# Windowed attention over eight images: projections, values, stacks and output spread over the units of neighbouring images

**Profile.** One profiled execution on the slowest core, in us unless ns is written; L12 is line 12 of the kernel. 1 busy time (PEld: TensorE's weight loads), 2 busy tenths in 40 slices (PEclk: granted clock), 3 DMA queues, 4 the chain that ended last, 5 costly groups with the idle time before them and its releaser, 6 DMA issues. The chain is left out here.

```text
span 5387.0 us, 107828 instructions
## 1 busy us (share of the span) xinstructions
PE 4753.9 (88%) x42040; PEld 3435.8 (64%) x42040; DVE 2615.3 (49%) x3971; ACT 2288.3 (42%) x4033; POOL 621.7 (12%) x756
## 2 busy tenths in 40 slices
PE   4599999999999676999999999999778888888887
PEld 2387887887888544666666666666545555555554
DVE  5634434434434356443544434434356565565565
ACT  4534334334334255332333333333255565555554
POOL 0000000000000000000000000000024353444344
PEclk9799999999999888999999999999889888888898
DMA  4222222222221243121221311312123313331331
GB/s 160 81 65 65 75 66 64 75 69 61 75 65 55 74 171 112 41 90 45 80 74 43 95 54 57 90 45 80 35 71 83 84 35 86 81 77 44 82 75 44
DMA packets 121840, 393.76 MB, mean 73 GB/s; under 512 B 32494, under 2 KB 51422, under 8 KB 117140
## 3 DMA queue, kind: packets, MB, share of 16 engines
q1 hardware_dynamic: 121332, 386.43, 24.4%
HBM read 300.32 MB, written 66.18 MB: 68 GB/s over the span
## 5 line engine op out<-in xcount | busy, mean ns | idle before, releaser
L140 PE MATMUL m_ps_y<-weights,m_hh 128*112 128x512 f16 (+1 forms) x6720 | 1363.8, 360 | 36.0 <-issue 22.0
L140 PE MATMUL l_ps_h<-l_xo,weights 128*128 128x224 f16 (+1 forms) x13824 | 1196.5, 248 | 11.3 <-issue 10.7
L140 PEld LDWEIGHTS l_ps_h<-l_xo,weights 128*128 128x128 f16 x13824 | 1172.3, 98 | 50.6 <-issue 14.8
L140 PEld LDWEIGHTS m_ps_y<-weights,m_hh 128*112 128x112 f16 x6720 | 844.9, 131 | 478.0 <-issue 50.4
L1767 DVE SCALAR_TENSOR_TENSOR a_sm<-a_ring,a_sm 112x392 f16<-112x392 f32 (+9 forms) x1408 | 650.0, 496 | 424.9 <-ACT a_sm L1866 413.6
L1866 ACT ACTIVATE a_sm<-a_ring 112x392 f16<-112x392 f32 (+9 forms) x1408 | 578.6, 450 | 466.7 <-PE a_ring L1952 269.0
L1972 PE MATMUL a_acc<-a_sm,a_v 112*64 112x392 f16 (+7 forms) x6720 | 585.1, 298 | 108.9 <-DVE a_sm L1767 103.4
L1660 POOL TENSOR_TENSOR a_sm<-a_sm,a_mask 112x392 f16<-112x392 f16 (+4 forms) x640 | 505.8, 797 | 741.4 <-DVE a_sm L1767 662.4
L1374 DVE TENSOR_TENSOR m_y<-m_ps_y,m_y 112x512 f16<-112x512 f32 x280 | 178.3, 637 | 795.3 <-ACT m_y L1330 795.3
L1330 ACT ACTIVATE m_y<-m_ps_y 112x512 f16<-112x512 f32 x280 | 154.5, 552 | 908.8 <-PE m_ps_y L140 908.8
L1940 PE MATMUL a_ring<-a_stacks 128*112 128x336 f16 (+11 forms) x1984 | 438.0, 311 | 81.2 <-DVE a_sm L1767 30.3
(11 more groups left out here) (178 smaller groups left out, 3959.2 us busy)
## 6 DMA issues: line engine op xcount, KB each, us to landing
l_cm<-pos_d SPq DMA_DIRECT2D x56, 882.0 KB, 6.0
m_cm<-pos_d SPq DMA_DIRECT2D x56, 882.0 KB, 6.5
a_stacks<-q_d SPq DMA_DIRECT2D x144, 196.0 KB, 7.6
h_d<-l_h SPq DMA_DIRECT2D x56, 448.0 KB, 3.0
o_h<-h_d SPq DMA_DIRECT2D x56, 448.0 KB, 3.7
m_h<-h_d SPq DMA_DIRECT2D x56, 448.0 KB, 3.4
l_row<-pos_d SPq DMA_DIRECT2D x56, 441.0 KB, 7.1
m_row<-pos_d SPq DMA_DIRECT2D x56, 441.0 KB, 7.3
```

The costliest lines, as they stand in the source:

```text
L140: mm = pe.matmul(out, lhs(a), rhs(b), start=start and i == 0, stop=stop and i == 2, skip_group_check=True)
```

**Timings so far.**

| | before |
|---|---|
| time, median of 3 runs | 5381.23 us |
| the profiled execution's own time | 5388.78 us |
| its span | 5387.0 us |
| mean granted TensorE clock | 0.937 |
| TensorE (PE) busy | 4753.9 us, 88% |
| VectorE (DVE) busy | 2615.3 us, 49% |
| ScalarE (ACT) busy | 2288.3 us, 42% |
| GpSimd (POOL) busy | 621.7 us, 12% |

**Task.**

```python
B, C, S, HEADS, WINDOWS = 8, 256, 28, 8, (1, 2, 4)
x = x + deform_convs(gn(x))            # not touched
# attention on gn(x); head size d = 32
q = sigmoid(einsum('bchw,oc->bohw', xn, Wq)); k = sigmoid(... Wk); v = einsum(... Wv)
v = v / maximum(norm(v, over d), 1e-12)
for w in WINDOWS:                      # boxes of 28, 14 and 7 pixels a side around each pixel
    attn = sum over d and over the box of q * k * v;  norm = the same without v
    outs.append(attn / (norm + 1e-6))
x = x + einsum(concat(outs), Wout) + bout
```

**Change tried.** The unit loop gets places in the ring of banks for other work: four output products of the previous image (units 17 to 23), eight halves of q and k of the next image (units 36 to 43) and seven v products of the next image (units 44 to 50). The sums are issued four places after the last scores of their unit (nine for the third window). The stacks are loaded pair by pair, v is scaled pair by pair, and there are four `sm` slots instead of three. The first image, the middle ones and the last are each written out.

```diff
-        RING, SLOTS, MOST_ROWS = 5, 3, 512 // S
+        RING, SLOTS, MOST_ROWS = 5, 4, 512 // S
...
+        Y_AT = [17, 19, 21, 23]
+        QK_AT = list(range(36, 44))
+        V_AT = list(range(44, 44 + NB))
+        others = sorted(Y_AT + QK_AT + V_AT)
+        NQK, NY, PLACES = len(QK_AT), len(Y_AT), NCH + len(others)
...
+        def lag(w):
+            return 2 * RING - 1 if w == MASKED else RING - 1
+        due_at = [[(last_place(u) + lag(w), u) for u in range(NU) if width(w, u)] for w in range(NW)]
...
+            def stack(b, p):            # one pair of heads: nine transfers, its own semaphore
...
+                    wait_both(sp, (k.s_qout, 32 * (b + 1)), (k.s_s, NCH * (b - 1) + chunk_at(PER * (p + 1))))
...
+            def image(b, first, last):  # order of the transfers
+                if not first:
+                    stack(b, 3)
+                    spread(b - 1, 3)
+                spread(b, 0)
+                if not first:
+                    store(b - 1)
+                if not last:
+                    load(b + 1)
+                spread(b, 1)
+                if not last:
+                    store_qk(b + 1, 0)
+                spread(b, 2)
+                if not last:
+                    store_qk(b + 1, 1)
+                    for p in range(PAIRS - 1):
+                        stack(b + 1, p)
...
+        RES_AT, XN_AT, VN_AT, V3_AT = 28, 34, 51, 3
...
+            def image(b, first, last):  # VectorE
                 for u in range(NU):
+                    if u in Y_AT and not first:
+                        y_sum(b - 1, Y_AT.index(u), place_of(u) % RING)
                     for e in range(2):
                         low(b, u, e)
+                    if u == V3_AT + 1:
+                        v_low(b, 3)
...
+                    if u == XN_AT:
+                        norm_of(b + 1)
+                    if u - 1 in QK_AT:
+                        qk_low(b + 1, QK_AT.index(u - 1))
+                    if u == VN_AT:
+                        lengths(b + 1)
+                    if u == VN_AT + 1:
+                        norm_v(b + 1)
+                    if u - VN_AT - 2 in range(PAIRS - 1):
+                        v_low(b + 1, u - VN_AT - 2)
...
+            def image(b, first, last):  # TensorE
                 for u in range(NU):
+                    if u in others:
+                        n = place_of(u)
+                        bank_free(b, n, first, last)
+                        if u in Y_AT and not first:
+                            y_product(b - 1, Y_AT.index(u), n % RING)
+                        if u in QK_AT and not last:
+                            qk_product(b + 1, QK_AT.index(u), n % RING)
+                        if u in V_AT and not last:
+                            v_product(b + 1, V_AT.index(u), n % RING)
+                        gathers(b, n, first)
+                    if u % PER == 0:
+                        pe.wait_ge(s_stack[u // PER], since(144 * (b + 1)))
+                    for e in range(2):
+                        for i in range(len(chunks(u))):
+                            n = place(chunk_at(u, e, i))
+                            bank_free(b, n, first, last)
+                            score(b, u, e, i)
+                            gathers(b, n, first)
```

More of the change, by code:

```diff
@@ L1474, in stage_attention @@
                  for t in (range(NB) if h == 0 else range(NB - 1, -1, -1))]
-        NU = len(units)
+        NU, PER, HALVES = len(units), 2 * NB, 2 * PAIRS
         def rows(w, h, t):
@@ L1481, in rows, with pieces @@
             return lo, max(lo, hi)
+        widths = [[(rows(w, h, t)[1] - rows(w, h, t)[0]) * S for p, h, t in units] for w in range(NW)]
         def width(w, u):
-            lo, hi = rows(w, *units[u][1:])
-            return (hi - lo) * S
+            return widths[w][u]
         def at_slot(w, u):
             return (0, width(0, u), 2 * HALF)[w]
-        def chunks(u):
-            n = (width(0, u) + width(1, u)) // S
+        def pieces(n):
             parts = -(-n // MOST_ROWS)
@@ L1584, in load, with store_qk @@
             def load(b):
-                if not (isinstance(b, int) and b == 0):
+                if not zero(b):
                     wait_both(sp, (k.s_res, b), (k.s_xn, CT * b))
                 sp.dma_start(xb[:, 0].rearrange("p k q -> p (k q)"), x1_d[b]).then_inc(k.s_x, 16)
[L1590 to L1598, removed]
+            def store_qk(b, i):
+                wait_all(sp, (k.s_qlo, NQK * b + NQK // 2 * (i + 1)),
+                         (s_stack[0], 144 * b), (s_stack[1], 144 * b), (s_stack[2], 144 * b),
+                         (s_stack[3], 144 * b))
+                sp.dma_start(qk_d[i].rearrange("m p h q -> p m h q"), qh[:, CT * i:CT * (i + 1)]
+                             ).then_inc(k.s_qout, 16)
+            def stack(b, p):
+                if zero(b):
+                    sp.wait_ge(k.s_qout, since(32))
+                else:
+                    wait_both(sp, (k.s_qout, 32 * (b + 1)), (k.s_s, NCH * (b - 1) + chunk_at(PER * (p + 1))))
                 for i, s, order in ((0, 1, (0, 1, 2)), (0, 2, (0, 1, 2)), (1, 0, (1, 2, 1))):
                     for j, h in enumerate(order):
[L1601 to L1604, removed]
+                        src = qk_d[i, p // 2].rearrange("(a d) h q -> d a h q", d=HD)[
+                            :, 2 * (p % 2):2 * (p % 2) + 2, h, :]
+                        sp.dma_start(stacks[HD * j:HD * (j + 1), s, 2 * p:2 * p + 2, :], src
+                                     ).then_inc(s_stack[p], 16)
             def spread(b, p):
@@ L1636, in _ @@
                          ).then_inc(k.s_const, 16)
[L1637 to L1643, removed]
-            for p in range(PAIRS):
-                spread(B - 1, p)
+            for i in range(2):
+                store_qk(0, i)
+            for p in range(PAIRS):
+                stack(0, p)
+            image(0, True, False)
+            with sp.Fori(1, B - 1) as b:
+                image(b, False, False)
+            image(B - 1, False, True)
+            spread(B - 1, 3)
             store(B - 1)
             sp.wait_ge(k.s_yout, since(16 * B))
[L1649 to L1662, removed]
+        OUT0_AT, OUT1_AT = 35, 8
         @block.gpsimd
@@ L1671, in _, with smallest @@
             pool.wait_ge(k.s_const, since(80))
+            def smallest(b, u, e):
+                p, h, t = units[u]
+                m = width(MASKED, u)
+                if not m:
+                    return
+                lo, _ = rows(MASKED, h, t)
+                of = at_slot(1, u) + (lo - rows(1, h, t)[0]) * S
+                at, into = (lo - (RB * t - low2)) * S, at_slot(MASKED, u)
+                pool.wait_ge(k.s_lo, since(NCH * b + chunk_at(u, e + 1)))
+                if not zero(b) or u >= SLOTS:
+                    pool.wait_ge(k.s_av2, since(freed(b, MASKED, u)))
+                pool.tensor_tensor(sm[:, u % SLOTS, e, :, into:into + m], sm[:, u % SLOTS, e, :, of:of + m],
+                                   mask[:, at:at + m].unsqueeze(1).broadcast_to([BP, 2, m]), ALU.mult
+                                   ).then_inc(k.s_smp, 1)
             def normalised(b, m, i):
@@ L1679, in normalised, with image @@
                                    ).then_inc(k.s_o, 1)
-            with pool.Fori(0, B) as b:
+            def image(b, first):
                 for u in range(NU):
                     for e in range(2):
[L1684 to L1688, removed]
+                        smallest(b, u, e)
+                    if not first and 0 <= u - OUT1_AT < 2 * NW:
+                        normalised(b - 1, 1, u - OUT1_AT)
+                    if 0 <= u - OUT0_AT < 2 * NW:
+                        normalised(b, 0, u - OUT0_AT)
+            image(0, True)
+            with pool.Fori(1, B) as b:
+                image(b, False)
+            for i in range(2 * NW):
+                normalised(B - 1, 1, i)
         NAMES = ("q", "k", "v")
+        RES_AT, XN_AT, VN_AT, V3_AT = 28, 34, 51, 3
         @block.vector
@@ L1729, in norm_of @@
                                       ).then_inc(k.s_xlo, 1)
[L1731 to L1738, removed]
@@ L1740, in norm_v, with qk_low @@
-            def norm_v(b):
[L1741 to L1748, removed]
+            def qk_low(b, j):
+                i, at = j // 2, slice(j % 2 * HALF, (j % 2 + 1) * HALF)
+                dve.wait_ge(k.s_qhi, since(NQK * b + j + 1))
+                dve.tensor_scalar(qh[:, i, 0, at], qh[:, i, 1, at], S_UP, None, ALU.mult
+                                  ).then_inc(k.s_qup, 1)
+                dve.wait_ge(k.s_qup, since(NQK * b + j + 1))
+                dve.scalar_tensor_tensor(qh[:, i, 2, at], qf[:, i % 2, at], S_UP, qh[:, i, 0, at],
+                                         ALU.mult, ALU.subtract).then_inc(k.s_qlo, 1)
@@ new lines, in _, with lengths @@
+            flat = vf[:].rearrange("p t c -> p (t c)")
+            by_head = flat.rearrange("p (h d) -> p h d", d=HD)
```

(263 more changed lines are left out.)

186 lines of the change are left out of this document (62 added, 124 removed).

**After the run.** Change in run time: -3.6%.

The kernel took 5184.83 us (median of four runs, 5183.09 to 5187.09) beside 5377.86 us for the kernel before on the same chip: a ratio of 0.964, 95% interval 0.9623 to 0.9657, or 193 us less. The profiled execution's span fell from 5387.0 to 5185.2 us.

The account below looks back on a forecast made before the run. TensorE was taken to set the pace inside an image but not between two. Six middle images at 150 instead of 180 us, 30 us from the first and 10 from last and start: 220 off 5381, so 5160 us, range 5095 to 5245.

Parts of the forecast that it names:

- The size of TensorE's work: Last image's 112.6 us of TensorE plus projections, values and output at about 25 us make 138 us per middle image.
- What remains beside it: Added 12 us per image for the loop's back edge, VectorE's lumps (lengths of v) and stacks landing just in time.
- The sum over the images: Six middle images save 30 us each, the first 30, the last and the start 10 together: 220 us off 5381.
- the stretch between two images: Between images: no TensorE in 5.3 us of store and 10.6 us of stacking; 14.9 us of output hides only part.
- the later sums: In the unit loop: sums four banks after their scores cover eviction latency; 9.5 us wait ahead of the widest sums.
- the wait for VectorE "inside the loop": In the unit loop, TensorE waits for VectorE's half of the scores, 9.5 us ahead of the widest sums alone.
- "busy 150 of 180": Per image of 180 us before the change, TensorE is busy for 150.5 us.
- the 30: TensorE's idle time in an image of 180 us before the change, about 30 us.
- the forecast's slower case: Added VectorE and ScalarE work stalls TensorE: 5 us in 20 units of seven images, about 5860 us; chance of slower 0.05.

**Why the prediction was right in time and wrong in its reason.**

The prediction held that an image would go from 180 to 150 us and the kernel to 5160 us. It measured 157 us an image and 5184.83 us, inside the range of 5095 to 5245 us. The size of TensorE's work was right: 138 us forecast, 140.1 us busy in a middle image. What remains beside it was put at 12 us and is 16.9 us (157 less 140.1). The sum over the images came out only in total: in the two profiled executions, 202 us apart, the six middle images together gave 149 us where 180 us were forecast, and the start and the first image gave 60 us, of which the last image and the end took back 8 us, where 40 us were forecast for all of these.

The reason was wrong. The prediction put the weight on the stretch between two images, where projections, store, stacks and output followed one another, and named the later sums second, at 9.5 us of waiting. **The main cause of the 193 us is the later sums.** With those alone, in the old kernel with its stretch between images untouched, the time was 5188.13 us (ratio 0.9642, interval 0.9615 to 0.9669), which can't be told from the whole change (0.964, 0.9623 to 0.9657). With everything spread but the sums put back close behind their scores, it was 5349.86 us beside 5376.73 us: 27 us. The fourth slot has no part in it that can be told (5192.67 us with three). That the time still fell into the range is in part luck: the later sums were worth more than the forecast gave them, the stretch between images less, and the two errors nearly cancel.

The step that failed is the sizing of the wait for VectorE "inside the loop". 9.5 us was the wait ahead of the widest sums. All sums together waited 12.8 us an image, in 25 pieces of at most 1.2 us (0.2 us with the later sums alone), and the loop lost more than that: it takes 140 us before and 117 us with the later sums alone. A pair of heads at the upper clock takes 31.5 and 27.2 us, so about 17 of the 23 us, if the four pairs gain alike, are waits and looser packing of matmuls. The granted clock of the loop, 0.89 and 0.95, is read as the likely rest; no run held the clock alone.

Busy time hid this. The 1410 matmuls of a middle image in the trace were busy for 150.3 us before and 140.1 us after, and the 1411 with the later sums alone for 135.4 us; the granted clock of these images was 0.89, 0.91 and 0.93, so part of the difference is the clock. So "busy 150 of 180" was not a floor. The Trainium skill, in "Trainium Kernel Development and Optimization", section "Performance Expectations", says that matmul busy time is a bad measure of how near a kernel is to its limit; these three numbers agree.

The stretch between images was worth less than forecast, for two reasons. First, it held only 40 - 28.4 = 11.6 us of idle time of the 30; the other 18 us were in the loop. Second, once the sums come later, filling it shortens nothing: an image is 157 us with the later sums alone and 157 us with the whole change. TensorE is idle for 21.6 us of it in the first and 16.9 us in the second, but busy for 135.4 and 140.1 us with the same matmuls, so 4.7 us less idle time are met by 4.7 us more busy time. The granted clock, 0.93 and 0.91, is the likely reason. The wait of TensorE's scores for VectorE to free a bank is 7.2 us an image, no less than with the later sums alone (7.1 us), and its longest piece, 3.94 us, stands behind the four operations for the lengths of v. Spreading these four over four units gave back 21 us, and cutting most of VectorE's added work to a few columns 45 us, or 6.4 us an image, with that wait down to 2.7 us. So the mechanism of the forecast's slower case (in-order work stalling TensorE through the five banks) is real, at 6.4 us an image where that case put 5 us in each of 20 units. What remains is open: no run took apart the share of the half-speed stretch at the image's end, of ScalarE's added work and of the bank that each product holds.

The clock in that place, in the new kernel, a middle image's end and the next one's start:

```profile
4353.00:4363.00 10.00, 9.76 (x110) 7.11 (x110) 6.33 (x16) 8.26 (x23) 3.58 (x5) 1.00 0.64 184
4363.00:4373.00 10.00, 6.06 (x62) 4.44 (x58) 9.27 (x13) 2.76 (x6) 4.62 (x5) 0.82 0.72 185
4373.00:4383.00 10.00, 5.84 (x47) 3.57 (x43) 6.25 (x15) 4.48 (x14) 0.64 (x2) 0.50 0.69 180
```

Columns are length, busy us (instructions) of matmul, weight load, VectorE, ScalarE and GpSimd, the granted clock, and the transfers. The clock is at its upper level until the 3.94 us wait (4366 to 4370 us), and at 1.2 GHz (0.50) behind it for some 20 us, to about 4390 us, with waits of 1.22 and 2.79 us on the way. That long wait is not needed for it: with VectorE's added work cut to a few columns the longest wait just before is 1.27 us, and the stretch at 0.50 still lasts 17 us. The Trainium skill, in "TensorE: Matmul & The Clock Gate", section "A second HAM failure mode: psum-queue depth-cycling", tells of a kernel that cycles through PSUM banks and whose short idle times between groups of matmuls swing the clock. The trace agrees in so far as the clock falls here at short waits (3.94 and 1.27 us). Over a whole middle image the clock does not follow the sum of the waits: it is 0.89 with 29.9 us of them before, 0.93 with 24.2 us with the later sums alone, and 0.91 with 15.6 us after.

That the stacks had to be spread with the rest was right: with only the store and the stacks put back between images the new kernel took 5275.35 us, 90 us more, with one wait of 14.3 us an image for the stacks.

**What to carry to other kernels.**

Where a matmul consumes what two other engines made from an earlier matmul, first try putting the consumer a little later; here a few moved lines gave all that a rewrite of the stage gave. Add up a short wait that recurs in every tile before a long one that is seen once an image, and don't take a matmul busy time as a floor. Run each part of a compound change by itself: the two parts here gave 27 and 189 us alone and 193 us together.

**What was not expected of the hardware.**

The turn of the loop over images shows as a wait of TensorE for nothing that the profile names ("issue"). Two lines from the timeline of the new kernel, at the starts of two images:

```profile
4224.15 0.88 PE L2102 MATMUL a_ring<-a_stacks 128*112 128x336 f16 x3 [3.01 <-issue]
...
4380.84 0.88 PE L2102 MATMUL a_ring<-a_stacks 128*112 128x336 f16 x3 [2.79 <-issue]
```

At the start of the second and of the last image, which are reached without jumping back, TensorE has no such wait:

```profile
4067.50 0.88 PE L2102 MATMUL a_ring<-a_stacks 128*112 128x336 f16 x3
...
5006.11 0.88 PE L2102 MATMUL a_ring<-a_stacks 128*112 128x336 f16 x3
```

That it is the jump is read from this, and no run tried it.
